# First layer of a cross-attention stack: the fourth block of weights transposed ahead of the second tile's normalised rows, with ScalarE's steps in the same order

**Profile.** How to read it: one execution, slowest core, us unless ns; L and a number is a source line. 1 busy time by engine, 2 the same in 40 slices (tenths; PEclk the granted TensorE clock), 3 DMA queues, 4 the chain that set the end, 5 groups by cost and what they waited for, 6 DMA issues and landing times.

```text
span 1140.5 us, 18505 instructions
## 1 busy us (share of the span) xinstructions
PE 1055.3 (93%) x6532; PEld 769.3 (67%) x6532; DVE 735.3 (64%) x1491; ACT 600.8 (53%) x1109; POOL 453.9 (40%) x436
## 2 busy tenths in 40 slices
PE   6989878799999977999989999999999999998998
PEld 3767755456665545777768866666788666667887
DVE  4868851567777626155568977667588776674553
ACT  3667764166665555354558753233587532345643
POOL 2778775424431104111224424333444243446241
PEclk9989998799999998998999999999999999999999
DMA  8010006777776021100013220000132100000000
GB/s 300 3 29 2 2 3 105 116 103 103 106 107 93 3 75 37 65 2 1 19 40 95 89 65 1 1 0 1 57 93 94 74 1 1 1 1 1 20 28 28
DMA packets 37152, 55.95 MB, mean 49 GB/s; under 512 B 12550, under 2 KB 29510, under 8 KB 34758
## 3 DMA queue, kind: packets, MB, share of 16 engines
q1 hardware_dynamic: 34998, 54.25, 21.4%
q10 hardware_dynamic: 2064, 0.52, 0.2%
HBM read 45.34 MB, written 9.18 MB: 48 GB/s over the span
## 4 chain that ended last, share of the span: by engine, by line
PE 70%; DVE 9%; POOL 8%; issue 5%; ACT 5%; DMA 2%; SPq 1%; POOLq 0%; ACTq 0%; DVEq 0%
PE ps L1170 8%; PE ps L1056 7%; PE ps L953 7%; PE ps L1149 7%; PE ps L1023 5%; PE ps L848 4%; PE ps L1067 4%; PE ps L1077 4%; PE ps L751 4%; POOL p L2086 3%; PE ps L815 3%; PE ps L1024 2%; PE ps L829 2%; ACT pT L1213 2%; ACT p L1216 1%
## 5 line engine op out<-in xcount | busy, mean ns | idle before, releaser
L1213 ACT ACTIVATE pT<-ps 128x512 f32<-128x512 f32 (+1 forms) x144 | 74.1, 558 | 155.4 <-PE ps L1161 123.8
L1719 DVE TENSOR_REDUCE nm<-ps 128x1 f32<-128x320 f32 x256 | 114.5, 486 | 51.8 <-PE ps L815 49.0
L1170 PE MATMUL ps<-v,pT 128*128 128x256 f32 x512 | 121.1, 389 | 8.0 <-DVE xr L1979 4.4
L2270 POOL TENSOR_TENSOR pn<-p,sm 128x1024 f32<-128x1024 f32 x32 | 60.8, 1901 | 152.4 <-DVE sm L1974 152.4
L2225 POOL TENSOR_TENSOR wl<-bun_m,wh 128x512 fp32r<-128x512 f32 x64 | 80.5, 1261 | 100.5 <-ACT wh L1213 100.5
L1149 PE MATMUL ps<-g,cT 128*128 128x512 f32 x256 | 114.8, 592 | 0.0
L1170 PEld LDWEIGHTS ps<-v,pT 128*128 128x128 f32 x512 | 95.5, 192 | 26.9 <-ACT pT L1213 15.1
L1023 PE MATMUL ps<-wb,hid_high 128*128 128x512 f32 x256 | 98.8, 422 | 0.0
L1216 ACT ACTIVATE p<-p 128x1024 f32<-128x1024 f32 (+1 forms) x64 | 68.5, 1070 | 51.7 <-DVE p L1966 47.2
L1216 ACT ACTIVATE pT<-ps 128x512 f32<-128x512 f32 x160 | 85.3, 606 | 15.4 <-PE ps L829 15.2
L815 PE MATMUL ps<-ks,qs 97*128 97x320 bf16 x256 | 71.7, 312 | 13.2 <-DVE nm L1719 7.7
(11 more groups left out here) (228 smaller groups left out, 2650.0 us busy)
## 6 DMA issues: line engine op xcount, KB each, us to landing
bun_m<-in_heads SPq DMA_DIRECT2D x32, 515.0 KB, 3.5
ks<-k_parts SPq DMA_DIRECT2D x48, 160.0 KB
qs<-q_parts SPq DMA_DIRECT2D x48, 128.0 KB
q_parts<-qp SPq DMA_DIRECT2D x8, 384.0 KB, 8.6
k_parts<-kp SPq DMA_DIRECT2D x8, 384.0 KB, 7.3
w<-in_w SPq DMA_DIRECT2D x2, 1024.0 KB, 4.9
xr<-in_x SPq DMA_DIRECT2D x1, 2048.0 KB, 15.9
out<-xr SPq DMA_DIRECT2D x16, 128.0 KB, 1.7
```

The costliest lines, as they stand in the source:

```text
L1170: last = mm(o, pT3[half][:, n, :], v3[:, bass.ds(i, 1), 4 * half + n, :], start=half == 0 and n == 0, stop=half == 1 and n == 3)
L1213: return nc.scalar.activation(o, x, ACT.Identity, bias=bias, scale=scale)
L1719: v.tensor_reduce(nm1[i % 2][:, t, h:h + 1], ps[:, u % 2, 0:KEYS1], X, ALU.max, negate=True).then_inc(D1t["maxima"].sem, 1)
```

**Old kernel.**

- time, median of 3: 1140.73 us (1137.78 to 1142.59)
- profiled execution: 1142.25 us, span 1140.5 us
- busy: PE, DVE, ACT, POOL: 93%, 64%, 53%, 40%
- granted TensorE clock, mean: 0.973
- 90 to 140 us (first layer): PE, DVE, ACT, POOL busy of 50 us: 45.46, 40.35, 38.86, 40.24
- same stretch, granted clock: 1.00
- exponential in place, 128x1024, mean (L1216): 1070 ns

**Computes.**

```python
q = hidden_state @ Wq + bq
k = encoder_hidden_state @ Wk + bk
v = encoder_hidden_state @ Wv + bv
scores = jnp.einsum('bkgld,bksd->bkgls', q, k) * scale + mask
attn = jax.nn.softmax(scores, axis=-1)
out = jnp.einsum('bkgls,bksd->bkgld', attn, v)
x = out.reshape(b, l, H) @ Wo + bo + hidden_state
x = (x - mu) * rsqrt(var + EPS) * gamma + beta
```

**Modification.** On TensorE, N-1 (transpose of the second tile's normalised rows) and T3 (transpose of the fourth block's weights) change places. On ScalarE, the exponential E3 goes ahead of the row step R-1, and the copies C3 ahead of the column copies N-1. No instruction is added, removed or altered, and the strings of VectorE and GpSimd stay.

```diff
-            for step, i, k in steps0("T1 N-2 S4 V1 H-1 S5 P-1 B0 B1 T2 S6 V2 N-1 T3 H0 S7 V3 P0 T4 Q2 B2 V4 B3"):
+            for step, i, k in steps0("T1 N-2 S4 V1 H-1 S5 P-1 B0 B1 T2 S6 V2 T3 N-1 H0 S7 V3 P0 T4 Q2 B2 V4 B3"):
                 if step == "Q":
@@ ScalarE
-            for step, i, k in steps0("Q1 O0 R-2 C1 N-2 H-1 O1 E2 C2 R-1 E3 O2 N-1 C3 H0 E4 O3 E5 C4"):
+            for step, i, k in steps0("Q1 O0 R-2 C1 N-2 H-1 O1 E2 C2 E3 R-1 O2 C3 N-1 H0 E4 O3 E5 C4"):
                 if step == "Q":
```

**Effect.** Run time went up by 0.82%.

| | before | after |
|---|---|---|
| median of 7 | 1140.73 us (1135.92 to 1145.10) | 1150.46 us (1146.33 to 1156.23) |
| ratio after / before | | 1.0082, 95% interval 1.0059 to 1.0105 |
| profiled execution, span | 1142.25, 1140.5 us | 1147.88, 1146.1 us |

The change is slower by 0.82%, about 9.4 us (1140.73 x 0.0082). The profiled execution is one of the quicker ones of the changed kernel (mean granted clock 0.973, as in the profile before; the median execution had 0.968), so its trace shows less of the loss than the medians do.

What follows compares the result with a forecast made beforehand. No first-layer engine was taken as full; the path ran through TensorE's head transpose and projection to VectorE's sum. Seven turns at 0.8 us added 5.6 us to 1140.73 us, forecasting 1146.3 us, range 1138.5 to 1150.5.

Steps and rivals of the forecast that it cites:

- The earlier transposes of the fourth block are off the path: First layer, TensorE: fourth block's transposes begin about 1.1 us sooner without gain, since values reading it stand behind the head transpose.
- The head transpose comes 0.8 us later: First layer, TensorE: bank 7 is emptied after the block's copies, so the head transpose starts at about 118.15 instead of 117.36.
- No slack takes it up: First layer: scores, values, projection, VectorE's sum, GpSimd's root and the keys' low parts follow in order, passing on the 0.8 us.
- Seven turns at 0.8 us, 5.6 us in all: First layer: seven of the turns have both steps, each 0.8 us longer, 5.6 us together.
- the filled idle time: ScalarE, first layer: the exponential fills its idle time; with head-transpose slack this counts 0.5 us in seven turns, giving 1137.2 us.

**Why the prediction had the mechanism and the direction right and the size too small.**

**Main cause.** The changed kernel is 0.82% slower (1150.46 against 1140.73 us) because ScalarE now empties bank 7 of the second tile's normalised rows only after both copies of the fourth block. The next head transpose writes the same bank, so TensorE stands idle 1.26 us before it, and scores, values and projection stand behind it on TensorE. The loss has two parts: a turn of the first layer is 0.59 us longer (18.54 against 17.95 us at the full clock), and TensorE's granted clock falls to its lower level after some of these waits; each part is about half of the loss, by an estimate below. With the head transpose in another bank, free of the wait and with nothing else undone, the kernel took 1133.49 us, 0.8% less than the 1143.31 us of the kernel before on the same chip. The kernel before with that bank and without that wait took 1141.77 us, no difference (ratio 1.0005, interval 0.9981 to 1.0028).

**"The earlier transposes of the fourth block are off the path": held.** They began 1.24 us earlier in the turn (the prediction had 1.1) and gained nothing, as their values stand behind the head transpose. Once that no longer waited, the changed order did gain: 17.14 us a turn instead of 17.95.

**"The head transpose comes 0.8 us later": right in kind, a bit too large.** Measured from the copies of the third block (112.92 us before, 115.88 us after), it starts 4.44 us behind them before and 5.05 us after, 0.61 us more. The sum had 0.8. It set the exponential and the column copies right at the end of their forerunners and took off some 0.05 us at the other steps, but in the trace a step begins about 0.1 us before its forerunner ends: the exponential at 116.92 takes 1.06 us and the row step starts at 117.89, and the heads' copy starts at 118.38 where the row step ends at 118.48. The Trainium skill, "ScalarE: Activation LUTs", in the section "What ACT_TABLE_LOAD costs", states that back-to-back activations overlap by about 93 ns. By that figure the trace agrees, with 0.09 and 0.10 us.

**"No slack takes it up": held.** The 0.61 us went through projection and sum into the turn, which grew by 0.59 us. In the first layer GpSimd's wait for VectorE's sum grew from 20.7 to 27.8 us, and VectorE's for the projection from 18.3 to 25.5 us; both hold what the clock cost as well.

**"Seven turns at 0.8 us, 5.6 us in all": this step failed.** The trace shows the wait in six turns, and at 0.59 us they are worth 3.5 us, while the measured loss is about 9.4 us. The sum left out TensorE's clock. In the profiled execution three turns lasted 19.50, 19.91 and 19.44 us instead of 18.54 us, 3.2 us more in all, each with a stretch at 1.2 GHz after a wait of the head transpose. The kernel before has full clock in those stretches. The seven executions of the changed kernel line up with their mean granted clock: 1146.33 us at 0.973, 1150.46 at 0.968, 1156.23 at 0.959.

Eight transposes of the identity, read by nobody and put into the wait, brought the changed kernel to 1143.28 us, a ratio of 1.0009 instead of 1.0082, with the turn still 18.54 us long. This shows that filling the idle time keeps the clock up and wins back most of the loss. It does not show that the wait alone brings the clock down: the kernel before with the head transposes in bank 6, which has no such wait, shows two stretches at 1.2 GHz in the same part. Nor is all that was won back the change's own loss, since the filling also took away a stretch near 80 us that the kernel before pays. Two comparisons at one clock give the size of the wait's part. The filled kernel takes some 4 us more than the kernel before where both have 0.977 or 0.978, and at 0.973 the changed kernel took 1146.33 and 1147.88 us where the profiled execution of the kernel before took 1142.25 us, 4.1 and 5.6 us less. So an estimate is 4 to 5 us for the wait and as much for the clock.

The Trainium skill, "TensorE: Matmul & The Clock Gate", in "A second HAM failure mode: psum-queue depth-cycling", tells of a kernel whose short idle times between groups of matmuls made the clock swing between its two levels. The trace here agrees as far as it goes: 1.26 us of idle time ahead of each of the three drops, no drop in those stretches once 1.04 us of it was filled.

The median of 1150.46 us lies 0.04 us inside the upper end of the predicted range, 1150.5 us. That it lies inside is partly luck: 0.8 us in seven turns, where the trace has 0.59 us in six, stood in for a part of what the clock cost.

**The exponential ahead of the row step: not the cause.** Alone it took 1139.85 us where the kernel before took 1143.31 us on that chip (0.9974, interval 0.9956 to 0.9991). The prediction named the filled idle time as what would count if the head transpose had slack, at 0.5 us a turn; alone it is worth 0.38 us a turn (17.57 against 17.95 us). It fills ScalarE's idle 0.70 us and delays the row step by only 0.23 us (in the changed kernel it starts 2.01 us behind the copies of the third block, before 1.78 us), which costs nothing.

**The end.** At the start of the second layer's steady part the changed kernel was 8.3 us behind (the same copy of values at 254.96 against 246.64 us), and the span grew by 5.6 us only. The rest came back later, where no instruction differs: the granted clock of this execution was 0.97 instead of 0.95 from 400 to 600 us, and stretches at the lower clock that the kernel before had at 526 to 533 and 1035 to 1038 us are not there. I take that for a difference between executions, not for a gift of the change, so the medians are the figure to trust.

**What to carry to other kernels.**

Before a step is pulled forward, ask what it pushes back on the engines that share its order, and which buffer that one frees: here two copies that nobody waited for yet (1.3 us) went ahead of the two (0.8 us) that free a bank. The same order is a gain once the next writer has a bank of its own, and the half of a change that only fills idle time can be kept alone. When a loss comes as idle time on TensorE, price it with the clock as well: the drops can cost as much as the wait (here 3.2 us in three turns, against 0.59 us a turn for the wait).

**What the runs showed of the hardware that I had not expected.**

- TensorE's granted clock fell to 1.2 GHz after three of the last four idle times of 1.26 us before the head transpose (at 101.44, 139.47 and 159.38 us, not at 120.93 us), for 3.4 us each time. Work that computes nothing, eight transposes of 1.04 us together, took these three away, and the ratio to the kernel before went from 1.0082 to 1.0009, each taken against its own runs of that kernel.
- The drops are not tied to this wait alone. The kernel before with the head transposes in bank 6 has no such wait, and its profile shows two drops where the kernel before shows none, each about twice as long (12 us at a mean of 0.74 and 0.72). TensorE had stood idle 0.64 and 0.51 us just ahead of each, as in the turns of the kernel before (0.63 and 0.51 us), which stayed at full clock:

```profile
134.12 0.44 PE L727 MATMUL ps<-cst,xn 128*128 128x128 f32 x2 [0.64 <-ACT xn L1214]
135.07 1.67 PE L701 MATMUL ps<-cst,p 128*128 128x128 f32 x8 [0.51 <-ACT p L1217]
```

```profile
136.00:148.00 12.00, 11.59 (x93) 9.20 (x93) 7.39 (x14) 8.35 (x17) 6.96 (x8) 0.74 0.01 1
156.00:168.00 12.00, 10.12 (x80) 7.78 (x78) 7.24 (x13) 7.55 (x16) 6.41 (x7) 0.72 0.01 3
```

  Its ten executions spread from 1136.93 to 1150.76 us, while the eleven of the filled kernel lie within 1141.55 to 1148.05 us. So a single profile is a poor measure of a change worth less than such a drop.
